# Block 0's token gather put ahead of a mask, weight loads held behind its rows, set-up work moved

**Profiler page.** How to read it: one execution, slowest core, us unless ns; L and a number is a source line. 1 busy time by engine, 2 the same in 40 slices (tenths; PEclk the granted TensorE clock), 3 DMA queues, 4 the chain that set the end, 5 groups by cost and what they waited for, 6 DMA issues and landing times.

```text
span 1660.6 us, 27940 instructions
## 1 busy us (share of the span) xinstructions
PE 1571.7 (95%) x9504; PEld 1217.5 (73%) x9504; DVE 1500.4 (90%) x2358; ACT 1062.1 (64%) x2121; POOL 1357.1 (82%) x722
## 2 busy tenths in 40 slices
PE   2789999999999999999999999999999999999964
PEld 1567778877777887777778777777877777787742
DVE  4389999999999999999999999999999999999981
ACT  4336666767666676766667676666767666677443
POOL 3578888988888898888889888888988888898750
PEclk9789999999999999999999999999999999999997
DMA  8244655544455464446555544555554456555430
GB/s 269 52 75 82 132 121 112 128 99 96 107 130 122 111 129 101 95 106 129 125 112 126 104 97 107 125 130 111 122 104 99 104 123 131 113 120 108 88 81 13
DMA packets 169451, 184.48 MB, mean 111 GB/s; under 512 B 19424, under 2 KB 154208, under 8 KB 169184
## 3 DMA queue, kind: packets, MB, share of 16 engines
q1 hardware_dynamic: 155488, 144.95, 43.2%
q0 software_dynamic: 5120, 20.98, 4.6%
q10 hardware_dynamic: 8704, 16.78, 2.8%
HBM read 29.53 MB, written 16.78 MB: 28 GB/s over the span
## 4 chain that ended last, share of the span: by engine, by line
PE 85%; ACT 4%; POOL 4%; DMA 2%; issue 2%; SPq 2%; DVE 1%; POOLq 0%; DVEq 0%; ACTq 0%
PE W L882 33%; PE W L1047 14%; PE W L1060 7%; PE O L1031 7%; PE R L882 6%; PE W L954 4%; PE W L968 4%; PE W L889 3%; SPq L351 2%; PE W L1069 2%; POOL kv L432 2%; PE W L1019 1%; PE W L1011 1%; DMA vB<-vT 1%; PE W L908 1%
## 5 line engine op out<-in xcount | busy, mean ns | idle before, releaser
L829 DVE TENSOR_TENSOR_SCAN state<-DK,state,kv 128x256 f32<-128x256 f32 x1024 | 688.7, 729 | 20.9 <-POOL kv L432 19.8
L432 POOL TENSOR_TENSOR kv<-vB,kT 128x1024 f32<-128x1024 f32 x256 | 604.9, 2370 | 23.8 <-DMA vB<-vT 16.5
L421 POOL TENSOR_TENSOR mx<-mx,xT 128x1024 f32<-128x1024 f32 x160 | 349.6, 2186 | 153.5 <-DVE mx L803 153.2
L839 DVE TENSOR_TENSOR state<-state,R 128x1024 f32<-128x1024 f32 x256 | 303.7, 1207 | 23.0 <-PE R L882 22.0
L1047 PE MATMUL W<-wo_s,yT 128*128 128x512 f32 x512 | 235.5, 604 | 8.0 <-POOL yT L454 8.0
L882 PE MATMUL W<-mx,wg_s 128*128 128x256 f32 x1024 | 231.9, 380 | 0.0
L882 PE MATMUL W<-mx,wv_s 128*128 128x256 f32 x1024 | 226.3, 379 | 0.1
L803 DVE TENSOR_TENSOR mx<-W,delta 128x512 f32<-128x512 f32 x320 | 209.6, 680 | 14.3 <-PE W L954 14.3
L882 PEld LDWEIGHTS W<-mx,wg_s 128*128 128x128 f32 x1024 | 195.1, 191 | 26.7
L882 PEld LDWEIGHTS W<-mx,wv_s 128*128 128x128 f32 x1024 | 192.2, 190 | 25.1 <-issue 0.3
L1047 PEld LDWEIGHTS W<-wo_s,yT 128*128 128x128 f32 x512 | 96.2, 197 | 108.5 <-issue 99.8
(11 more groups left out here) (111 smaller groups left out, 2901.9 us busy)
## 6 DMA issues: line engine op xcount, KB each, us to landing
vB<-vT SPq DMA_DIRECT2D x1024, 128.0 KB, 3.3
out_h<-h ACTq DMA_DIRECT2D x32, 512.0 KB, 5.0
zs<-zs SPq DMA_DIRECT2D x32, 64.0 KB, 1.9
state<-in_wx SPq DMA_DIRECT2D x1, 1280.0 KB, 8.4
wv_s<-in_wv SPq DMA_DIRECT2D x1, 1024.0 KB, 17.0
state<-in_w_ffn_t SPq DMA_DIRECT2D x1, 1024.0 KB, 21.9
state<-in_w_ffn SPq DMA_DIRECT2D x1, 1024.0 KB, 24.5
h<-in_tok,idx_u POOLq DMA_INDIRECT x64, 6.0
```

What stands on the lines that cost most here:

```text
L421: nc.gpsimd.tensor_tensor(m, m, xT[:, n.off % 2, :, 1:TB + 1], ALU.add).then_inc(p_add, 1)
L432: nc.gpsimd.tensor_tensor(kv[:, at:at + 2, :, :], vB[:, slot:slot + 2, :, :], kT[:, j.off % 2:j.off % 2 + 1, :, :].to_broadcast([P, 2, HH, ...
L829: ins = nc.vector.tensor_tensor_scan(state[:, v, hh, 1:TB + 1], d_t[:, hh, :], kv[:, v % KVRING, hh, :], state[:, v, hh, 0:1], ALU.mult, A ...
L839: nc.vector.tensor_tensor(s, s, R[:, :].rearrange("p (m a t) -> p m a t", m=1, a=HH).to_broadcast([P, 2, HH, TB]), ALU.mult)\
```

**Starting point.**

- measured time, median of 3 runs: 1663.07 us (1660.99 to 1665.45)
- profiled execution, its own time: 1662.42 us
- its span: 1660.6 us
- TensorE busy: 1571.7 us (95%)
- VectorE busy: 1500.4 us (90%)
- GpSimd busy: 1357.1 us (82%)
- ScalarE busy: 1062.1 us (64%)
- chain that ended last: TensorE, ScalarE, GpSimd, DMA: 85%, 4%, 4%, 2%
- DMA moved in the first 60 us: 11.25 MB
- DMA rate in 8 to 12 us: 358 GB/s

**Reference program.**

```python
h = W[x] + A[x] @ B                       # 8 x 1024 tokens, width 512, rank 16
h = h + attn(layernorm(h))                # RWKV-6 mixer, shown below
h = h + layernorm(h) @ binarise(Wf).T + bias

def attn(x):                              # 32 heads, key width 8, value width 16
    delta = shift(x) - x
    z = tanh((x + delta * mu_x) @ Wx1).reshape(..., 5, 32)
    mr, mw, mk, mv, mg = einsum('blnr,nrd->blnd', z, Wx2)
    r = (x + delta * mr) @ Wr
    w = tanh((x + delta * mw) @ Ww1) @ Ww2 + bw
    k, v, g = (x + delta * mk) @ Wk, (x + delta * mv) @ Wv, (x + delta * mg) @ Wg
    decay = exp(-exp(w))
    # per token: o = r . (S + bonus * k v);  S = S * decay + k v
    return (groupnorm(o) * gn_w + gn_b) * silu(g) @ Wo

binarise = lambda w: where(w >= 0, 1, -1) * mean(abs(w), row)
```

**Modification.** Block 0's gather is issued before the four passes that build `head_mean`; the other three follow after them. The sync engine waits for block 0's rows before it issues the loads from `wx2` on, and `ww1` and `wk` go before the two FFN weights. ScalarE takes one logarithm at the end of its set-up, so the table is loaded there. The copy of the shift weight moves from ScalarE (after block 0's `agT`) to VectorE, and `binarise()` moves on VectorE from block 0's second low-rank sum to after its first mix. The functions of GpSimd that stand between are moved up unchanged and left out here.

```diff
@@ semaphores
+        c_ln = sem("ln_table_loaded")
@@ sync
             sp.dma_start(wx1_s[:, :, :], rows(wx1)).then_inc(w_x1, 16)
+            sp.wait_ge(rows_in[0], 16 * TC)
             sp.dma_start(wx2_in, wx2.rearrange("p (m n) -> p m n", m=5)).then_inc(w_x2, 16)
             sp.dma_start(wv_s[:, :, :], rows(wv)).then_inc(w_v, 16)
+            sp.dma_start(ww1_s[:, :, :], rows(ww1)).then_inc(w_w1, 16)
+            sp.dma_start(wk_s[:, :, :], rows(wk)).then_inc(w_k, 16)
             sp.dma_start(wf_t, rows(w_ffn_t)).then_inc(w_f, 16)
             sp.dma_start(wf, rows(w_ffn)).then_inc(w_f, 16)
-            sp.dma_start(ww1_s[:, :, :], rows(ww1)).then_inc(w_w1, 16)
-            sp.dma_start(wk_s[:, :, :], rows(wk)).then_inc(w_k, 16)
             sp.dma_start(ww2_s[:, :], ww2).then_inc(w_w2, 16)
@@ gpsimd
+            pool.wait_ge(idx_st, 3)
+            gather(Block(0), 0)
             for vi in range(VG):
                 ins = nc.gpsimd.affine_select(out=head_mean[:, :, :], in_=head_mean[:, :, :], compare_op=ALU.not_equal, fill=1.0 / HV,
                                               base=-NH * vi, pattern=[[0, VG], [-1, NH]], channel_multiplier=1)
...
-            pool.wait_ge(idx_st, 3)
-            for n in range(4):
+            for n in range(1, 4):
                 gather(Block(n), 0)
@@ scalar
             ins.then_inc(c_rank, 1)
 
+            nc.scalar.activation(lnv[:, 1, 1, 0:1], eps_s[:, 0:1], ACT.Ln).then_inc(c_ln, 1)
+            act.wait_ge(c_ln, 1)
+
@@ scalar, lora_rows
                 nc.scalar.activation(agT[:, :], w[:, 0:P], ACT.Copy).then_inc(a_ag, 1)
-                if first(n):
-                    act.wait_ge(w_x2, 16)
-                    nc.scalar.activation(wx2_s[:, :, :], wx2_in, ACT.Copy).then_inc(c_w, 1)
@@ vector, low_shift_weight
+                dve.wait_ge(w_x2, 16)
+                nc.vector.tensor_copy(wx2_s[:, :, :], wx2_in).then_inc(c_w, 1)
                 dve.wait_ge(c_w, 1)
@@ vector, add_lora
                 if first(n) and c == TC - 1:
                     low_shift_weight()
                     centre_value_weight()
-                    binarise()
@@ vector, mix_times_delta
                                         delta[:, 2 * i:2 * i + 2, :], ALU.mult).then_inc(free[BANK[name]], 1)
+                if first(n) and part == 1:
+                    binarise()
```

More of the change, by code:

```diff
@@ L380, in _ @@
                                         base=HK - 1 - HK * NH // HH * hh, pattern=[[0, VG], [HK, NH]], channel_multiplier=-1).then_inc(c_k, 1)
[L381 to L389, removed]
             def gather(b, _):
@@ L460, in _ @@
             pool.wait_ge(idx_st, 3)
-            for n in range(4):
+            gather(Block(0), 0)
+            for vi in range(VG):
+                ins = nc.gpsimd.affine_select(out=head_mean[:, :, :], in_=head_mean[:, :, :], compare_op=ALU.not_equal, fill=1.0 / HV,
+                                              base=-NH * vi, pattern=[[0, VG], [-1, NH]], channel_multiplier=1)
+                if vi < VG - 1:
+                    ins.then_inc(c_sel, 1)
+                    count += 1
+                    pool.wait_ge(c_sel, count)
+                else:
+                    ins.then_inc(c_k, 1)
+            for n in range(1, 4):
                 gather(Block(n), 0)
```

**Outcome.** The kernel needs nearly the same time, 0.26% less.

The changed kernel takes 1659.26 us, median of 9 runs (1656.92 to 1661.41), against 1663.75 us for the kernel before (9 runs, 1660.99 to 1665.45). The ratio is 0.9974, 95% interval 0.9964 to 0.9984: 2.7 to 6.0 us faster. In the profiled executions the span went from 1660.6 to 1655.1 us, 5.5 us less. The profiled execution of the changed kernel (1656.92 us) was the fastest of its nine, that of the kernel before (1662.42 us) lay 1.3 us under its median, so the traces show about 1 us more than the medians do.

What follows compares the result with a forecast made beforehand. TensorE (95% busy) bounds the long middle, but a serial chain in the first 60 us shifts everything behind it. 4.1 + 1.3 = 5.4 us of 1663 leave it: 1657.7 us predicted, range 1654.0 to 1661.5.

Steps and rivals of the forecast that it cites:

- the case that had 0.42: Whole kernel: time within 0.3% of the kernel before; chance 0.42, against 0.52 for faster and 0.06 for slower.
- The rows: Block 0's start: second gather starts near 5.7 us, flies 4 to 5.4 us alone, lands about 10.4 instead of 14.49; gain 4.1 us.
- The table load: ScalarE, before block 0's logarithm: the load of 1.28 us goes into the set-up, ending near 9.8 us; gain 1.3 us.
- The moved weight work should stay hidden: VectorE: binarising, 5.1 us, runs from near 37 to near 42 us, inside 6.57 us of idling before block 1's split.
- The centring: VectorE, before the split of z: shift-weight copy (about 2.3 us) and centring end near 29 us, the split near 33.
- The other side: FFN weights land some 10 us late, VectorE blocks in binarising before block 1's rows: about 1669 us; chance of slower 0.06.

**Why the prediction was right.**

The forecast was 1657.7 us, 5.4 us less, faster by over 0.3% as the likeliest case. Measured were 1659.26 us, 4.5 us or 0.26% less, with an interval of 0.16 to 0.36%. Direction and range held, while the median lies just on the other side of the 0.3% line, in the case that had 0.42. In the traces, where the changed kernel's execution is the fastest of its nine, the gain is 5.22 us at VectorE's first work on block 1's rows (its low-rank split, near 45 us) and 5.5 us at the last store.

**Main cause: block 0's rows arrive 4.67 us earlier, and they do so because the large weight loads wait for them and the gather goes first.** Without that wait, with everything else of the change kept, the gather flew 8.48 us instead of 4.41, the rows came only 0.59 us earlier than before the change, and the kernel took 1662.86 us, 0.9994 of the time before (0.9985 to 1.0004). Without holding the loads, the times resolve nothing of the gain. Not all of that loss is the rows: of 5.42 us lost by the first projection of the decay rank, 4.08 are the rows, 0.56 GpSimd's shift difference, which then met VectorE's centring of the value weight, and 0.78 slower matmuls ahead of the first mix (VectorE's product with the shift difference, which GpSimd's mixing add and then the projection follow).

**The rows (forecast 4.1 us, measured 4.67).** The forecast put the second gather at about 5.7 us and its flight alone at 4 to 5.4 us; it was issued at 5.41 us and flew 4.41. The reason given, that the flight of 7.09 us came from sharing the queues with weight loads, is confirmed: with the masks ahead of the gather again but the loads held, it flew 4.72 us. What the forecast did not say is that the two halves need each other. Gathering ahead of the masks alone brought the rows 0.59 us earlier, holding the loads alone 2.36 us (14.62 to 12.26), both together 4.67. Beside the loads, most of the 1.99 us of earlier issue went into a longer flight.

The Trainium skill, page "DMA: Bandwidth & Descriptors", section "Queues, rings and completion order", says that each DMA engine takes turns between the queues it has work for, packet by packet. The trace agrees as far as it goes: with loads in flight the gather was not shut out, but took 8.48 us instead of 4.41; the turns themselves no run here shows.

**The table load (forecast 1.28 us, measured 1.23).** Rows 4.67 us earlier became a logarithm 5.90 us earlier (21.18 to 15.28). With the load put back in block 0, the logarithm and all behind it came 1.1 to 1.2 us later. It fitted into ScalarE's set-up, which ended at 9.77 us, 0.7 us before ScalarE was needed.

**"The moved weight work should stay hidden" was the step that failed in part.** The binarising was hidden from VectorE's own next job, as forecast: no wait for the FFN weights, and 3.73 us to spare before block 1's split. It was not hidden from GpSimd. Its first operation, a conversion of 1.22 us, ran at the same time as GpSimd's mixing add, which is on the chain and took 3.09 us instead of 2.18. That gave back 0.91 us, and the lead fell from 5.91 us at the first mix to 4.99 at the decay-rank projection. With the binarising held until the add had ended, the add took 2.17 us although the weight loads still ran; beside the conversion with the queues empty, in the kernel without held loads, it took 3.08 us. The forecast looked only at the idle time of the engine that got the work, not at its neighbour.

The Trainium skill, page "SBUF — State Buffer", section "SBUF: two separate sides", says that VectorE and GpSimd share a pair of ports under an exclusive lock, which a GpSimd operation and certain VectorE operations hold for their whole length. The trace agrees: the add overlapped the conversion by 1.06 us and grew by 0.91.

**The centring was nearly not hidden.** Centring the value weight stands on VectorE ahead of the split of z, the result of block 0's token-shift rank. The forecast had the centring end near 29 us; it left VectorE idle for only 0.24 us before that split at 32.62, because the value weight landed 16.0 us after its issue, at 26.2 us. The forecast priced the landing of the last held load (near 33 us; measured 33.7) and not of this one, though it waited too: in the kernel before it landed 17.0 us after an issue at 3.24 us. With the binarising held until the add had ended, it landed at 27.0 us and the split of z was 0.46 us late; with the table load put back, it landed at 27.3. So the held loads have no room left, and part of the spread between runs of the changed kernel may come from there; that was not separated.

**The rest.** 4.67 + 1.23 - 0.91 = 4.99 us at the decay-rank projection; 5.22 at block 1's split, as the last matmuls of that projection ran faster (0.38 us each against 0.53): the granted clock had risen to 1.00 (the 2.4 GHz level) before them, where the kernel before had a mean of 0.69 under its last ones; 5.5 at the end. The stages after 45 us carried the lead through, as forecast. The timed median gives 4.5 us with an interval that holds all of these. That the total came so near the forecast is in part luck: the rows gave 0.57 us more than forecast, and the add took back 0.91 us that the forecast did not have. The new order of the weight loads and the shift weight's copy on VectorE were not taken back by themselves.

**The other side.** The forecast priced late FFN weights at about 1669 us. Its own rows give less: weights at 43 us and a binarising chain of 5.1 us end near 48 us, 4.7 us behind the forecast split of 43.4, which makes about 1662.4 us. The case did not arise; the second FFN weight landed at 33.7 us.

**What to carry to other kernels.**

At the start of a kernel, order transfers by who waits: let the first data that the serial chain needs fly alone and hold bulk loads until it has landed; issuing it earlier beside the bulk was worth little here (0.59 us of 1.99). Then check the deadlines of the held loads, which become the next chain (0.24 us of room here). When work is moved into an engine's idle time, look also at what the neighbour that it disturbs is doing then.

**What the runs showed of the hardware.**

- VectorE's conversion of 128x2048 elements took 1.22 us where it started ahead of GpSimd's add, and 2.18 us in the kernel before, where it began under GpSimd's shift difference. Whichever came second paid: the add 0.91 us, the conversion 0.96 us. With the gather behind the masks, GpSimd's shift difference paid 0.56 us under one VectorE operation, and the next VectorE operation took 2.38 us instead of 0.74 under it.
- TensorE's spreading matmuls (128x256) took 0.28 us in the changed kernel and 0.41 us in the run without held loads and in the one with the binarising behind the add, with a granted clock of 1.00 in the records of all three. The time between the split of z and the first mix was 2.44 us in the one and 3.22 us in the others. In the kernel before, the same matmul took 0.28 us while the record gave 1.00 and 0.41 us after it had fallen to 0.50 (the 1.2 GHz level) at 41.1 us, in the middle of these matmuls. So 0.41 us is what the lower level costs, and the record of the two runs probably misses it; why they had it there was not found. It is most of a microsecond on the chain that no edit aimed at. First the kernel before (two matmuls, two stretches), then the run without held loads; the third figure from the end of a stretch is the granted clock:

```profile
39.23 0.28 PE L940 MATMUL W<-z_low,rank_sel 128*128 128x256 f32 x1
41.57 0.41 PE L940 MATMUL W<-z_low,rank_sel 128*128 128x256 f32 x1
38.93:40.93 2.00, 1.24 (x8) 1.03 (x9) 0.02 (x1) 0.60 (x1) 0.00 (x0) 1.00 0.00 0
40.93:42.53 1.60, 1.05 (x7) 0.76 (x5) 1.29 (x2) 0.51 (x1) 0.19 (x1) 0.55 0.00 0
```

```profile
38.34 0.41 PE L943 MATMUL W<-z_high,rank_sel 128*128 128x256 f32 x1
37.67:39.67 2.00, 1.24 (x5) 0.94 (x5) 0.02 (x1) 0.60 (x1) 0.00 (x0) 1.00 0.00 0
```

- A gather of 128 rows (two in flight) landed 4.3 to 4.7 us after its issue with the bulk loads held (the second one, which the chain waits for), and after 7.1 to 8.5 us under them.
